# GpSimd holds its indirect transfers back until two units of the first attention have their shifted scores

**Profiler page.** One profiled execution on the slowest core, in us unless ns is written; L12 is line 12 of the kernel. 1 busy time (PEld: TensorE's weight loads), 2 busy tenths in 40 slices (PEclk: granted clock), 3 DMA queues, 4 the chain that ended last, 5 costly groups with the idle time before them and its releaser, 6 DMA issues.

```text
span 208.2 us, 2892 instructions; the slowest of 8 cores (191.9 to 208.2 us)
## 1 busy us (share of the span) xinstructions
PE 155.3 (75%) x1105; PEld 114.4 (55%) x1105; DVE 134.6 (65%) x275; ACT 99.3 (48%) x169; POOL 88.4 (42%) x80
## 2 busy tenths in 40 slices
PE   6609911100987997978899985879999999998773
PEld 2206600000675875854786563658788988883331
DVE  4796800002698897689999699892260980849991
ACT  2318600002667667479987674043766233282311
POOL 8997777730092000001990029965039000020660
PEclk9999965555589998799999999589999999999999
DMA  5999524320000005992000000000000000000001
GB/s 119 274 348 311 147 89 115 99 63 0 3 0 3 0 5 176 248 319 68 0 0 3 0 2 0 0 0 3 0 3 0 0 3 0 0 0 2 0 3 50
DMA packets 8016, 12.78 MB, mean 61 GB/s; under 512 B 1426, under 2 KB 6290, under 8 KB 7746
## 3 DMA queue, kind: packets, MB, share of 16 engines
q1 hardware_dynamic: 6434, 9.90, 15.4%
q0 software_dynamic: 1152, 2.30, 4.4%
q10 hardware_dynamic: 416, 0.39, 0.7%
HBM read 12.33 MB, written 0.26 MB: 60 GB/s over the span
## 4 chain that ended last, share of the span: by engine, by line
PE 44%; DVE 25%; another core or an unknown queue 13%; ACT 9%; DMA 3%; issue 2%; POOL 2%; SPq 0%; ACTq 0%
PE psum L1352 5%; PE psum L1260 4%; PE psum L1337 4%; PE psum L1322 4%; PE psum L1299 3%; DMA freq<-in_freq 3%; DVE ternary L659 2%; PE psum L1359 2%; DVE diag L672 2%; DVE turns L455 2%; PE psum L1173 2%; PE psum L1286 2%; PE psum L1226 2%; ACT QT L900 1%
## 5 line engine op out<-in xcount | busy, mean ns | idle before, releaser
L395 POOL TENSOR_SCALAR ternary<-ident,ws 128x128 f32<-128x128 f32 x12 | 8.9, 756 | 34.5 <-DVE wi L650 34.5
L1359 PE MATMUL psum<-warm,onesb 128*128 128x512 bf16 x75 | 21.6, 430 | 1.6 <-POOL eps L345 1.6
L503 DVE COPY work<-psum 128x1024 bf16<-128x1024 bf16 x2 | 1.4, 686 | 24.7 <-remote 24.7
L1299 PE MATMUL psum<-xnT,Wq 128*128 128x256 f32 x64 | 16.5, 415 | 0.5 <-ACT xnT L875 0.5
L871 ACT ACT_TABLE_LOAD x11 | 14.1, 1283 | 2.0 <-issue 1.8
L1352 PE MATMUL psum<-heads,work 128*128 128x256 f32 x64 | 15.0, 380 | 0.0
L1299 PEld LDWEIGHTS psum<-xnT,Wq 128*128 128x128 f32 x64 | 13.1, 211 | 2.7 <-issue 0.7
L902 ACT ACTIVATE work<-psum 128x1024 bf16<-128x1024 bf16 x2 | 2.0, 1022 | 26.4 <-remote 26.4
L1359 PEld LDWEIGHTS psum<-warm,onesb 128*128 128x128 bf16 x75 | 7.5, 108 | 10.0 <-issue 2.8
L1352 PEld LDWEIGHTS psum<-heads,work 128*128 128x128 f32 x64 | 11.7, 190 | 1.3
L414 POOL TENSOR_TENSOR ternary<-ternary 128x704 f32<-128x704 f32 x1 | 1.7, 1671 | 24.7 <-DVE ternary L705 24.7
(11 more groups left out here) (245 smaller groups left out, 450.6 us busy)
## 6 DMA issues: line engine op xcount, KB each, us to landing
Wq<-in_Wq SPq DMA_DIRECT2D x1, 2048.0 KB, 11.9
heads<-in_Wo SPq DMA_DIRECT2D x1, 2048.0 KB, 17.8
ternary<-in_Wg0T SPq DMA_DIRECT2D x1, 1024.0 KB, 9.3
ternary<-in_Wu0T SPq DMA_DIRECT2D x1, 1024.0 KB, 11.3
ternary<-in_Wd0T SPq DMA_DIRECT2D x1, 1024.0 KB
kv<-in_Wk SPq DMA_DIRECT2D x1, 512.0 KB
kv<-in_Wv SPq DMA_DIRECT2D x1, 512.0 KB
X<-in_x SPq DMA_DIRECT2D x1, 256.0 KB, 4.1
```

Of the source, the lines that this page charges most:

```text
L395: last = p.tensor_scalar(diagw[:, n, r, :], ident[:, :], ws8[:, n, r:r + 1], None, ALU.mult)
L1299: last = mm(bank(n % 2)[:, D * i:D * (i + 1)], Wq1[:, c, HD1 * h:HD1 * (h + 1)], xnT[:, c, :, :].rearrange("p t n -> p (t n)"), start=(c = ...
L1359: mm(bank(b), onesb[:, :], warm[:, :], start=True, stop=True)
```

**Old kernel.**

| what | before |
|---|---|
| median of 3 runs | 221.39 us |
| the three runs | 209.69, 222.5, 221.39 us |
| span of the profiled execution, slowest core | 208.2 us |
| span of its fastest core | 191.9 us |
| TensorE busy, of 208.2 us | 155.3 us (75%) |
| VectorE busy | 134.6 us (65%) |
| ScalarE busy | 99.3 us (48%) |
| GpSimd busy | 88.4 us (42%) |
| indirect transfers (software queue) | 1152 packets, 2.30 MB |

**Task.**

```python
x = x + L0_xattn(layernorm(x), ctx, pos)       # 32 heads of 8, rotary positions
x = x + L0_ffn(layernorm(x))                   # Hadamard rotation, ternary weights, 1024 hidden
x = x + L1_xattn(layernorm(x), ctx, mask)      # 16 heads of 128, 8 of keys and values
x = x + L1_ffn(layernorm(x), up_idx, down_idx) # fp8 rounding, 704 hidden

def _qlinear(qx, scale_x, scale, W, idx, out_idx=None):   # of L1_ffn
    Wr = W[:, idx]
    w_scale = max(abs(Wr), axis=1) / 448.0
    y = qx * scale_x @ (_fp8(Wr / w_scale) * w_scale).T * scale
    return y if out_idx is None else y[:, out_idx]
# g and u = _qlinear(..., up_idx, out_idx=down_idx), y = _qlinear(qt, ..., w_down, down_idx)
```

**Modification.** GpSimd waits once more ahead of its first indirect transfer: until st_made is 2, that is until `shifted0` of units 0 and 1 is done.

```diff
--- before.py
+++ after.py
@@ -373,6 +373,7 @@
 
 
                 pool.wait_ge(idx_loaded, 64)
+                pool.wait_ge(st_made, 2)
                 for r, rows in enumerate(ROWS1):
                     p.indirect_dma_start(ddidx[0:rows, r:r + 1], None, ins["didx_table"], bass.IndirectOffsetOnAxis(didx[0:rows, r:r + 1], 0)).then_inc(dd_loaded, 16)
                 pool.wait_ge(pool_set, 7)
```

**Forecast.** The prediction took the kernel to be bounded on die 1 by a stretch in which nearly nothing runs. It summed 221.4 - 13.4 (gap gone) + 2 (later transfers) = 210.0 us, between 201 and 223 us.

**After the run.** Run time went up by 2.9%.

| what | before | after |
|---|---|---|
| median of all executions | 219.55 us (4, 209.69 to 222.5) | 218.87 us (4, 216.07 to 226.5) |
| ratio of the times, after to before | 1 | 1.029, 95% interval 1.017 to 1.041 |
| span of the profiled execution, slowest core | 208.2 us | 214.7 us |
| its own time | not kept | 216.53 us |
| the die with the gap, median of its cores | 206.2 us (die 1) | 212.4 us (die 0) |

By the ratio the kernel got slower, by 1.7 to 4.1%. The two medians lie level only because most executions of before, and some of after, ran several per cent longer at a lower granted clock on some cores; the ratio leaves these out.

A forecast was written before the change was run, and what follows sets the result against it.

The forecast's parts named there:

- The gap that was to go: Core 7, die 1, 24.1 to 50.5 us: 26.4 us put down to an unknown queue, laid to GpSimd's 24 indirect transfers.
- the 13.4 us: Whole kernel: what die 1 gets back if the gap goes, 206.2 us less die 0's 192.8 us.
- past the place of the gap: First attention: the wait moves the 24 transfers from 16.0 to about 33.6 us, beyond where the gap stood.
- its strongest rival: Later attention units: gap comes back, nothing saved, 2 us added, about 223 us; slower kernel given 0.16.
- 2 us of cost: GpSimd's queue after the wait: about 1.1 us of the shift shows, about 1 us more from shared DMA engines.
- a median of 221.4 us: Whole kernel: the starting time from which 13.4 us were taken and to which 2 us were added.
- 1.1 us: GpSimd's next work, which waited 16.5 us for VectorE: about 1.1 us of the 17.6 us shift shows.
- sharing the DMA engines with Wq1's load: Last gathered rows: they now share the DMA engines with the load of Wq, estimated at about 1 us more.
- The lowest of the three times of before: Times of before, 6% apart: if the lowest had a gap, the new time can go well under 209 us.

**Why the prediction was wrong.**

**The main cause of the measured slowdown.** GpSimd issues 24 indirect transfers (it gathers weight rows by an index). While it does, word of TensorE's finished products reaches the other engines late on one of the two dies, by up to 28 us, and ScalarE, VectorE and then TensorE stand still, with few instructions in between, until 2 to 7 us after the last transfer. The wait did not remove that stretch, it moved it and made it longer: from 24.1 to 50.5 us (26.4 us) to 37.1 to 70.0 us (33 us). With the wait set to five units in place of two it moved on again, to 45.9 to 79.3 us. The die that sets the time went from 206.2 to 212.4 us in the profiles, and the kernel takes 1.029 times as long (1.017 to 1.041). That the transfers' indirect form is behind it was shown by making all 24 plain, of the same bytes on the same queue: the kernel took 194.76 us without the wait and 194.98 us with it, with no such stretch on any core. Those plain transfers fetched the rows in another order, so order is not separated from form.

**Why it grew.** Read on one core of each kernel the stretch grew by 6.6 us; by all four cores of the die, ScalarE's last exponentials of the first attention began at 75.3 to 78.0 us before and at 81.0 to 83.7 us after, 5.0 us later by the medians. In the kernel before, GpSimd started at 14.7 us and the stretch began only at 24.1 us, when TensorE came to its first run of short transposes. The first seven transfers, the six of the index table and one more, passed for nothing. The wait sets all 24 beside TensorE's short matmuls, and the stretch begins 2.4 us after the first. With the six transfers of the index table put back ahead of the wait the stretch was 22.5 us long and the kernel took 218.63 us against 221.86 us of before on the same chip, with ranges that overlap. With 12 indirect transfers in all it was 8.3 us early and 15.5 us late. The stretch is 1.4 to 1.7 us for each transfer that ends in it (26.4 / 17, 33 / 22, 33 / 24, 22.5 / 16, 8.3 / 5, 15.5 / 10). That is a little over the 1.25 us from one issue to the next: it lasts as long as the transfers do and a few microseconds more. That the kind of TensorE's work sets the start is argued from these starts; no run varied that work alone.

**Why 26 us of standstill cost 13.4 us.** The clock gave half of it back. When GpSimd began its 12 diagonal products, in the first feed-forward part, the die with the stretch was 25.8 us behind the other (95.7 against 69.9 us, medians of four cores in the kernel before). From there to the end it took 109.8 to 111.0 us and the other die 122.8 to 122.9 us: TensorE's granted clock from 85 to 190 us was 0.96 to 0.98 there and 0.80 on the other. With all transfers plain, where no core had a gap, the same part took 110.8 and 112.4 us on the two cores at 0.94 and 0.96 and 119.1 to 120.6 us on the six at 0.82 to 0.83. Where the cores with the stretch had a mean clock of only 0.81 to 0.84, in the runs beside the experiments, they took 214 to 217 us, 22 to 27 us more than the other die: there next to nothing was given back.

**The gap that was to go.** The prediction saw the gap, laid it to the indirect transfers, and still had the 13.4 us come back, since the transfers, moved from 16.0 to 33.6 us, would then stand "past the place of the gap". That step failed: the gap went along with the transfers and none of the 13.4 us came back. It treated the gap as something of the place at 25 us that the transfers would miss, and nothing in the profile bore that out: by its own account of the cause the gap had to follow the transfers. What spoke against it stood in the same profile: on the disturbed die GpSimd's transfers ran without a break across the gap's start and until 6.7 us before its end (last one 42.96 to 43.86 us, end of the gap 50.53 us), and 33.6 us itself lies inside a gap of 24.1 to 50.5 us.

**The other side.** The prediction named this outcome as its strongest rival (the gap comes back among the later units), with 223 us, and gave a slower kernel 0.16. Its mechanism was right, and its size too small: it had the gap come back at the same length with 2 us of cost on top, and the die with the gap lost 6.2 us. The median of 218.87 us lies in the range of 201 to 223 us, 8.9 us from the 210.0 us. That it lies in the range is luck, since the gain that the 210.0 us were built on did not come.

**The base of the sum.** The sum took 13.4 us, read in an execution with a span of 208.2 us, off a median of 221.4 us. The two don't belong together. Without any gap the kernel took 194.76 us, where on the same chip it took 218.32 us by the median with it, so the removal of the gap is worth 23.6 us from such a base and 14.4 us from 209.16 us, the lowest time there. Even had the gap gone, 210.0 us would very likely have been too high.

**The 2 us of cost.** The prediction let GpSimd's queue show 1.1 us and sharing the DMA engines with Wq1's load 1 us. The free die, which has no gap in either kernel, lost 4.1 us (192.8 to 196.9). One term was under-sized and one missed. The last rows came 2.8 us after GpSimd was ready for them, and VectorE then waited 2.6 us for the product. And GpSimd's product now ran beside VectorE's small instructions: one of 0.23 us took 2.99 us. Two transfers on the same core also took 1.81 and 1.85 us to issue in place of 0.95 us; VectorE was then rounding 128x2048 from float32 to bfloat16 (1.22 us from 60.08 and from 64.91 us). The Trainium skill ("SBUF — State Buffer", the box on the "DVE blocks DMA" trap) says that GpSimd can't write the descriptors of its transfers while VectorE holds the ports they share, as it does in its two-port modes; the trace agrees, with 0.9 us more on both, and 0.8 to 1.0 us more on two transfers of each of the other three cores of this die. With plain transfers the medians of the kernel differ by only 0.2 us, but at a like granted clock (0.85 to 0.875) the cores took 192.1 us with the wait and 189.0 us without: there too GpSimd's product ran beside VectorE's small instructions, and one of 0.17 us took 2.03 us. On the die with the gap this is not what counts: there GpSimd's products were through at about the gap's end, and it then waited 27 to 31 us for VectorE, so that die's loss is the longer stretch.

**The lowest of the three times of before.** The prediction held open that 209.69 us had a gap in it and that its removal could bring the time well under 209 us. It very likely had one: a time lies about 1.8 us above the longest span (216.53 and 214.7 us after), so 209.69 us goes with a span like before's 208.2 us; and an execution of before that took 209.16 us, on the chip of the runs with plain transfers, had 204.8 to 207.4 us on the cores of one die and 188.7 to 190.1 us on those of the other. Without any gap the time was 194.76 us there, 7% less. The change left that gain where it was.

**What to carry to other kernels.**

When a stretch of idle time is laid to a neighbour's work, moving that work moves the stretch; before forecasting that it vanishes, ask which run of instructions it would then lie beside, and whether the other engines are idle in any window at all. Read the two dies or cores apart: here one die's trace held the fault and the other the same program without it, and that gives a first size of what can be won and the shape of the cause before any run; but the granted clock differed between them, so the difference of the spans is less than the length of the gap. In this kernel the first seven indirect transfers, issued before TensorE's short matmuls began, cost nothing, and those beside them made a standstill of about 1.5 us each on one die. So in a kernel with many of them it is worth trying to issue them first, or to make plain those whose rows need no index; that this holds elsewhere no run here shows.

**What the runs showed of the hardware.**

- During GpSimd's indirect transfers word of TensorE's products arrives late on one die: ScalarE's copy of a product that TensorE started at 41.39 us began at 70.00 us. GpSimd's own issue (0.95 us each) went on at its pace meanwhile, and VectorE's signal to TensorE took under 0.2 us (46.94 to 47.08 us).
- In the two kernels in which the stretch began at TensorE's transposes, TensorE itself slowed to a matmul every 0.7 to 3.1 us, with nothing to wait for that the profile shows, and most of these starts lie a multiple of about 0.73 us apart, which is not the 1.22 us of GpSimd's transfers; before it, transposes went out every 0.06 us (27 in 1.67 us).
- It is one die at a time. In each of the kernels with indirect transfers whose profile was read, all four cores of one die had it and none of the other, and which die it was changed: die 1 in the profile of the kernel before, die 0 in the 14 later executions of it, by their spans, and in all the others. Why one die and not the other, and by what path the signals are held, stays open. All executions were recorded with the spans of their cores; whether the stretch comes without any recording is not shown.
- The Trainium skill ("Perfetto Trace Analysis", Tensor Engine Instruction) says that the end that a profile gives for a matmul is computed, and that the signal is pushed only once PSUM has acknowledged the data and then has to spread. That is why such a delay is not seen in TensorE's rows and has to be read from those who wait; here it was up to 28 us.
- A plain transfer that GpSimd issues, on the same software queue, does none of this: 24 of them took 0.53 us each to issue, and no core had a gap.
- GpSimd and VectorE hold each other up: an instruction of VectorE on 2 columns took 2.99 us in place of 0.23 us beside GpSimd's product of 3.43 us, and GpSimd's issue of a transfer 1.81 us in place of 0.95 us beside VectorE's rounding of 128x2048.
